# The first floor of a batch moves from VectorE to ScalarE, and both of its products move up in TensorE's order

**Trace summary.** How to read it: one execution, slowest core, us unless ns; L and a number is a source line. 1 busy time by engine, 2 the same in 40 slices (tenths; PEclk the granted TensorE clock), 3 DMA queues, 4 the chain that set the end, 5 groups by cost and what they waited for, 6 DMA issues and landing times. The chain is left out here.

```text
span 935.6 us, 16778 instructions
## 1 busy us (share of the span) xinstructions
PE 626.5 (67%) x5210; PEld 502.6 (54%) x5210; DVE 746.4 (80%) x2356; ACT 585.1 (63%) x868; POOL 565.0 (60%) x1057
## 2 busy tenths in 40 slices
PE   2560148878878888987887897879934501977760
PEld 1330016657656766766766765667834501967750
DVE  5799798999999999999999999996657400566661
ACT  3450697797797797798798788784352100455541
POOL 3180466877877877887888787653243174055554
PEclk9795559999999999999999989989985555999985
DMA  8240001113122112121221211204000053555300
GB/s 257 82 74 17 0 12 35 24 23 47 23 24 46 24 31 39 30 40 24 43 27 24 47 23 23 47 1 118 1 1 0 14 193 116 170 167 153 117 19 13
DMA packets 90631, 50.80 MB, mean 54 GB/s; under 512 B 69403, under 2 KB 82078, under 8 KB 90544
## 3 DMA queue, kind: packets, MB, share of 16 engines
q1 hardware_dynamic: 87728, 43.31, 19.4%
q0 software_dynamic: 2816, 6.43, 1.9%
HBM read 21.12 MB, written 12.35 MB: 36 GB/s over the span
## 5 line engine op out<-in xcount | busy, mean ns | idle before, releaser
L1488 DVE SCALAR_TENSOR_TENSOR za<-za,acb 128x256 f32<-128x256 f32 (+1 forms) x512 | 201.9, 458 | 1.9 <-POOL acb L561 1.9
L1499 DVE CUSTOM_DVE_ANT_0 za<-score,za 128x256 f32<-128x256 f32 (+1 forms) x512 | 148.2, 351 | 3.7 <-issue 1.4
L788 PE MATMUL score<-opd 32*128 32x256 f16 (+1 forms) x1024 | 80.0, 255 | 98.6 <-DVE zb L1466 94.4
L869 PE MATMUL yps<-pt,vone 128*72 128x128 f32 x1024 | 136.2, 291 | 0.0
L869 PEld LDWEIGHTS yps<-pt,vone 128*72 128x72 f32 x1024 | 123.7, 153 | 8.8 <-issue 4.9
L1466 DVE TENSOR_SCALAR zb<-score 128x1024 f32<-128x1024 f32 x96 | 113.7, 1216 | 12.6 <-PE score L788 12.5
L847 PE MATMUL tra<-ident,za 128*128 128x128 f32 x768 | 119.5, 280 | 0.0
L602 POOL TENSOR_TENSOR za<-za,zb 128x1024 f32<-128x1024 f32 x32 | 75.0, 2362 | 72.5 <-ACT zb L1208 40.8
L788 PEld LDWEIGHTS score<-opd 32*128 32x128 f16 x1024 | 30.5, 94 | 142.4 <-DVE zb L1466 120.6
L1208 ACT ACTIVATE zb<-zb 128x1024 f32<-128x1024 f32 x96 | 101.5, 1057 | 3.0
L1171 ACT ACTIVATE za<-za 128x1024 f32<-128x1024 f32 x96 | 101.5, 1062 | 0.0
(11 more groups left out here) (217 smaller groups left out, 1312.0 us busy)
## 6 DMA issues: line engine op xcount, KB each, us to landing
za<-in_w SPq DMA_DIRECT2D x40, 256.0 KB, 2.7
rows_d<-za SPq DMA_DIRECT2D x1, 5280.0 KB, 21.3
za<-rows_d SPq DMA_DIRECT2D x10, 528.0 KB, 3.9
out_x<-zb,za POOLq DMA_INDIRECT x40, 2.5
xin<-in_x SPq DMA_DIRECT2D x1, 512.0 KB, 4.8
opd<-stk SPq DMA_TRANSPOSE x32, 4.5
rows_d<-big,zb POOLq DMA_INDIRECT x32, 2.4
big<-in_wo SPq DMA_DIRECT2D x1, 256.0 KB
```

The lines of the kernel that those rows point to most:

```text
L788: last = nc.tensor.matmul(bank2[:, col:col + width], opd[32 * r:32 * r + 32, par, kind, 0, tt, g, :], opd[32 * r:32 * r + 32, par, kind, 1 ...
L869: last = nc.tensor.matmul(yps[0:YW, col:col + P], vflat[:, par, t, first:first + YW], weights_of(b, k)[:, n, :], start=(k == 0 and n == 0) ...
L1488: last = V.scalar_tensor_tensor(v, v, acb[:, par, tt * H + h:tt * H + h + 1], v, ALU.mult, ALU.mult)
L1499: last = V.tensor_tensor_reduce(out=v, in0=bank2[:, col:col + width], in1=v, scale=1.0, scalar=-3.0e38, op0=ALU.add, op1=ALU.max, accum_ou ...
```

**Timings so far.**

| | before |
|---|---|
| median of 3 runs | 939.02 us (938.0 to 939.21) |
| the profiled execution's own time | 937.34 us |
| its span | 935.6 us |
| TensorE busy | 626.5 us, 67% |
| VectorE busy | 746.4 us, 80% |
| ScalarE busy | 585.1 us, 63% |
| GpSimd busy | 565.0 us, 60% |
| line 1466, VectorE, 96 floors | 113.7 us, 1216 ns each |

**Task.**

```python
inner = -jnp.einsum('bhti,bhsi->bhts', q_hyp[..., :1], k_hyp[..., :1]) + jnp.einsum('bhtd,bhsd->bhts', q_hyp[..., 1:], k_hyp[..., 1:])
mdot = jnp.maximum(-inner, 1.0 + 1e-06)          # the "floor"
dist = jnp.arccosh(mdot)
scores_hyper = -(dist * dist) / curv_k
scores = (1.0 - alpha) * scores_euclid + alpha * scores_hyper
attn = jax.nn.softmax(scores, axis=-1) * spike_mask
```

**Change tried.** ScalarE computes the floor of chunk 0 as relu(x - M_MIN\*HS\*HS), which is lower than before by the constant (M_MIN - 1)\*HS\*HS; the two roots of this chunk add it back in their bias. ScalarE does this for batch s+1 between the log of chunk 3 and the maxima of chunk 4. TensorE makes both first products of the next batch earlier: the first in front of the turn of chunk 3, the second in front of that of chunk 4. VectorE joins its last mix item ahead of `normalise`. Semaphore w_ok now counts the other five floors, wa_ok the first one.

```diff
@@ TensorE
                     if used == "floor":
-                        pe.wait_ge(w_ok, at * NC_ + n + 1)
+                        if n == 0:
+                            pe.wait_ge(wa_ok, at + 1)
+                        else:
+                            pe.wait_ge(w_ok, at * (NC_ - 1) + n)
@@ TensorE, step
                     attend(b, bpar, 1)
+                    produce(s + 1, 1 - par, build, True, 0, free=(s, users[-2]))
                     turn(b, bpar, 3)
-                    produce(s + 1, 1 - par, build, True, 0, free=(s, users[-2]))
                     turn_max(b, bpar, 4)
+                    produce(s + 1, 1 - par, build, True, 1, free=(s, users[-1]))
                     turn(b, bpar, 4)
-                    produce(s + 1, 1 - par, build, True, 1, free=(s, users[-1]))
                     turn_max(b, bpar, 5)
@@ ScalarE, step
-                        act.wait_ge(w_ok, s * NC_ + c + 1)
-                        nc.scalar.activation(za[:, par, c, :], zb[:, c, :], ACT.Sqrt,
+                        low, high = 0.0, 1.0
+                        if c == 0:
+                            act.wait_ge(wa_ok, s + 1)
+                            low, high = edge[:, 1:2], edge[:, 2:3]
+                        else:
+                            act.wait_ge(w_ok, s * (NC_ - 1) + c)
+                        nc.scalar.activation(za[:, par, c, :], zb[:, c, :], ACT.Sqrt, bias=low,
                                              scale=0.5 / (HS * HS)).then_inc(s1_ok, 1)
                         act.wait_ge(s1_ok, s * NC_ + c + 1)
-                        nc.scalar.activation(zb[:, c, :], zb[:, c, :], ACT.Sqrt, bias=1.0,
+                        nc.scalar.activation(zb[:, c, :], zb[:, c, :], ACT.Sqrt, bias=high,
                                              scale=0.5 / (HS * HS)).then_inc(s_ok, 1)
...
                     log(s, par, c)
                     if has_two and c == 1:
                         feature_y(s - 2)
+                    if c == 3 and s + 1 < NB:
+                        floor(s + 1)
                     if has_prev and c < 4:
                         evac_max(s - 1, c + 1)
...
+            def floor(s):
+                act.wait_ge(m_ps, s * NC_ + 1)
+                if s > 0:
+                    act.wait_ge(zp_ok, (s - 1) * ZP + 1)
+                nc.scalar.activation(zb[:, 0, :], score[0][:, :], ACT.Relu, bias=edge[:, 0:1]).then_inc(wa_ok, 1)
...
+            floor(0)
@@ VectorE
+            V.memset(edge[:, 0:1], -M_MIN * HS * HS).then_inc(edge_ok, 1)
+            V.memset(edge[:, 1:2], 0.5 * LEAST / (HS * HS)).then_inc(edge_ok, 1)
+            V.memset(edge[:, 2:3], 1.0 + 0.5 * LEAST / (HS * HS)).then_inc(edge_ok, 1)
...
-                    low(0)
                     low(1)
                     square(b, bpar, 0)
...
                     add_roots(s, par, 5)
+                    top(5)
                     if has_two:
                         normalise(s - 2)
-                    top(5)
                     return
```

More of the change, by code:

```diff
@@ L54, in sandwich @@
     NC_ = len(CHUNKS)
+    LEAST = (M_MIN - 1.0) * HS * HS
     HALVES = 2 * NC_
@@ L117, in sandwich @@
         sc1 = sb("sc1", [P, 4])
+        edge = sb("edge", [P, 3])
         mu = sb("mu", [P, NT])
@@ L276, in sandwich @@
         w_ok = sem("w_ok")
+        wa_ok = sem("wa_ok")
+        edge_ok = sem("edge_ok")
         s1_ok = sem("s1_ok")
@@ L1242, in step @@
                     evac_max(s - 1, 5)
+            def floor(s):
[3 more added lines that the diff above has]
+                nc.scalar.activation(zb[:, 0, :], score[0][:, :], ACT.Relu, bias=edge[:, 0:1]).then_inc(wa_ok, 1)
             lengths_root(1)
             factors(1)
+            act.wait_ge(edge_ok, 3)
+            floor(0)
             act.wait_ge(xs_zero, 16)
@@ L1558, in step @@
                     if kind == "floor":
-                        floor(s, c, score[pos % 2], has_prev)
+                        if c > 0:
+                            floor(s, c, score[pos % 2], has_prev)
                     else:
```

**Effect.** The kernel now needs 2.5% more time.

| | before | after |
|---|---|---|
| median | 938.51 us (936.41 to 939.21, 4 runs) | 961.82 us (959.94 to 963.51, 4 runs) |
| ratio, 95% interval | | 1.0252 (1.0226 to 1.0277) |
| span of the profiled execution | 935.6 us | 961.8 us |
| TensorE busy | 626.5 us | 623.5 us |
| VectorE busy | 746.4 us | 717.0 us |

The kernel became 2.5% slower. VectorE is busy 29.4 us less, and no engine is busy 26 us more. The 16 floors that left VectorE are 113.7 - 94.4 = 19.3 us of that; its 512 squares, whose number didn't change, took 187.5 us instead of 201.9 us. With the new order alone and all floors on VectorE they take 187.5 us too; no run shows why.

The account below looks back on a forecast made before the run. The prediction took a chain of ScalarE and TensorE by turns to bound each step. It took off 1.5 us for TensorE's slack and 1 us at the loop's end, giving 936.6 us, range 928 to 941 us.

Parts of the forecast that it names:

- The sum as I gave it: Whole kernel: 1.5 us off, half the 3 us from TensorE's 0.21 us slack over 14 steps, and 1 us at loop's end.
- A second chain beside VectorE, made of ScalarE and TensorE by turns: Batch loop: ScalarE from chunk 4's maxima to the next step's first turn, then TensorE back to those maxima; closes without VectorE.
- TensorE's work in that chain is the same, so the chain keeps its length: TensorE's stretch, busy 13.71 of 13.92 us at full clock: first product only swaps with a turn; at most 0.21 us lost.
- The relu costs nothing in the gap of 1.58 us in which ScalarE waited for the maxima: ScalarE before chunk 4's maxima: the relu, about 1.06 us, fits the 1.58 us gap, costing and giving nothing.
- 1 us gained at the loop's end: At the loop's end VectorE enters its last scores about 1.4 us early, saving 1 us.
- The way to the other side that I gave: Late relu or second product delaying chunk 4's turn: 0.3 us a step, 4 us in all; slower by over 0.2%: chance 0.12.

**Why the prediction was wrong.**

I had forecast 936.6 us, within 928 to 941 us; 961.82 us were measured, against 938.51 us before. (The sum as I gave it, 939.02 - 1.5 - 1, makes 936.5 us.)

**The main cause.** The change gathers most of TensorE's idle time into one wait of about 5 us directly ahead of the turn of chunk 0, and TensorE comes out of it at half clock in the stretch of the step in which its own work sets the pace: before the change it was busy 13.71 of the 13.92 us that begin there. Granted clock over the 6 us from that turn: 1.00 in the ten steady steps before, 0.50 to 0.78 in every step after. The work from that turn to the next product took 3.48 us before and 6.01 and 6.27 us in two steps after; a step grew from between 34.2 and 34.6 us in that steady part to between 35.7 and 37.3 us (all but the first). With the wait filled by 18 matmuls that compute nothing needed, the clock stayed at 1.00, the step took 34.49 us and the kernel 933.05 us instead of 961.82 us.

**A second chain beside VectorE, made of ScalarE and TensorE by turns, sets the step: right.** VectorE lost a floor of 1.2 us a step and waits for products now. At full clock, with 18 additional matmuls filling the wait in both, the steps of the new order were 34.49 us with the floor on ScalarE, VectorE busy for 31.93 us of them, and 34.31 us with it on VectorE, busy for 32.94 us. The kernel before took 34.29 us on average in its ten steps that began at full clock, with VectorE busy 33.98 us of one of them. So less work on VectorE didn't shorten the step.

**TensorE's work in that chain is the same, so the chain keeps its length: this step failed.** The count of matmuls is the same, but I carried their durations over at full clock. The clock didn't stay there: the work from the turn to the next product, 3.48 us in the forecast's chain, took 6.01 and 6.27 us. I had summed the waits by how long they are and not asked where the time that they free goes. Before the change TensorE waited for VectorE's floors in several pieces of up to 1.4 us, between 6 and 16 us ahead of the turn of chunk 0, and the dip of the clock that followed lay in a stretch with room in it. The trace before shows it: the clock was 0.73 between 443.07 and 449.31 us, and one group of 16 matmul instructions took 3.31 us there instead of 1.97 us.

```profile
437.17 0.39 PE L788 MATMUL score<-opd 32*128 32x256 f16 x4 [0.50 <-DVE zb L1466]
438.30 0.39 PE L788 MATMUL score<-opd 32*128 32x256 f16 x4 [0.74 <-DVE zb L1466]
441.95 0.41 PE L788 MATMUL score<-opd 32*128 32x128 f16 x8 [1.36 <-DVE zb L1466]
444.13 3.31 PE L869 MATMUL yps<-pt,vone 128*72 128x128 f32 x16
```

The turn lost nothing by it, as TensorE still waited 0.44 us for ScalarE afterwards. After the change, in one step of the trace, TensorE was done with its products at 461.9 us and waited until 466.62 us. The slow time moved from ahead of the turn to behind it.

**The relu costs nothing in the gap of 1.58 us in which ScalarE waited for the maxima: right, but the roots were left out.** The relu took 1.12 us, and 0.43 us of the gap remained. The two roots of that chunk now read their bias from memory and take 1.15 us each instead of 1.04 and 1.06 us. By these durations that is an estimated 0.20 us of the chain, and 0.18 us is the difference of the steps at full clock with and without the floor on ScalarE.

**1 us gained at the loop's end: there, but its reason is not shown.** The 14 steps grew by 26.9 us and the spans by 26.2 us. Ahead of these steps the kernel after is 139.50 - 138.72 = 0.8 us slower; behind them it takes 961.8 - 650.38 = 311.4 us instead of 935.6 - 622.70 = 312.9 us, 1.5 us less. No run tells whether VectorE's earlier last scores made that.

**The way to the other side that I gave, a late relu or a second product that holds up the turn of chunk 4, 943 us: the wrong mechanism.** The relu was done before the maxima came; at full clock the new order alone took 34.31 us a step, against 34.29 us on average before, so it held up nothing on balance. The direction came out by another way and with nearly six times the size (23 against 4 us).

**Which part did it.** The order alone, with all floors on VectorE, took 959.56 us, so it suffices. With the second product and the last mix item put back, which leaves the relu and the first product's earlier place, the kernel took 957.67 us, with a wait of 2.6 us and clocks of mostly 0.72 to 0.78. Which of those two makes this wait is open: no run has the relu with the whole old order, or the first product's move alone. The kernel before shows how near it stands to this itself. The 6 us after the turn in four of its steps, early to late:

```profile
208.60:214.60 6.00, 6.00 (x48) 5.08 (x49) 6.00 (x20) 4.07 (x7) 5.15 (x12) 0.76 0.70 90
244.08:250.08 6.00, 6.00 (x61) 5.20 (x62) 6.00 (x20) 4.09 (x8) 5.15 (x12) 1.00 0.48 90
278.28:284.28 6.00, 6.00 (x61) 5.20 (x62) 6.00 (x21) 4.09 (x8) 5.35 (x12) 1.00 0.51 91
312.47:318.47 6.00, 6.00 (x61) 5.20 (x62) 6.00 (x22) 4.09 (x8) 5.18 (x13) 1.00 0.46 87
```

```profile
208.60 0.58 PE L842 MATMUL tra<-mrow,pick 128*128 128x128 bf16 x4 [2.34 <-ACT xin L1178]
244.08 0.38 PE L842 MATMUL tra<-mrow,pick 128*128 128x128 bf16 x4 [2.25 <-ACT xin L1178]
278.28 0.38 PE L842 MATMUL tra<-mrow,pick 128*128 128x128 bf16 x4 [1.93 <-ACT xin L1178]
```

At 208.60 us the wait ahead of the turn was 2.34 us, the clock 0.76, and the step 244.08 - 208.60 = 35.48 us. The next two, with clocks of 1.00, took 34.20 and 34.19 us; the waits ahead of the turns fell from 2.25 to 1.93 and 0.64 us, and the kernel stayed there for seven steps more, until at 587.01 us a wait of 1.43 us and a clock of 0.72 came back. So the length of this one wait doesn't decide alone: the clock stayed at 1.00 behind waits of 2.25 and 1.93 us and was 0.72 behind one of 1.43 us. What else decides, no run isolates. The way from one state to the other I read so: at full clock ScalarE and TensorE are done no later than VectorE, whose lead melts, and so does the wait; a wait that never melts, since VectorE has less to do or the order lets it run further ahead, stays and costs the clock each time. The melting is in the trace; the reason for it is argued and not shown. Nor is it shown that this is why the kernel before spreads from 932 to 946 us, as only one of its executions has a trace here.

The Trainium skill has the rule in "TensorE: Matmul & The Clock Gate", section "What's actually happening": "the default state is throttled, and activity releases the throttle", and its table there has two states, 1.2 and 2.4 GHz. The traces agree: all granted clocks here lie between 0.50 and 1.00, and filling the wait took them to 1.00 over the 6 us behind the turn. Its section "HAM oscillation — how this bites in real kernels" describes a wait that comes back in every turn of a loop and makes the start of each next turn slow; here it is a wait for ScalarE, and it cost about 2 us a step, 36.5 us on average (510.88 / 14) against 34.49 us.

**What to carry to other kernels.**

Where TensorE and another engine hand a chain to each other, ask of each change where TensorE's idle time will lie afterwards, not only how much there is: many short waits ahead of work with room can be worth more than one long wait ahead of work without. A granted clock under 1.00 in a stretch of the profile before is a warning, even where it costs nothing, since a new order can move it onto the path. Before a loss is put down to the instructions that were moved, compare the durations of the same matmuls in both traces; if they differ, fill the wait and see, with a filling shorter than the wait.

**What the runs showed of the hardware.**

- More work made the kernel faster. 18 fp32 matmuls a step, 4.18 us of TensorE's time, brought the changed kernel from 961.82 to 933.05 us. It is then also 0.6% faster than the kernel before (ratio 0.9942, 0.9913 to 0.9972). In the traces, with spans of 931.5 and 935.6 us, the gain lies behind the 14 steps, which took 483.42 us against 483.98 us: the step after them took 27.45 us instead of 30.73 us, and in the kernel before it began at a clock of 0.57. The kernel before with the same matmuls was not run.
- In the kernel with the relu and the first product early, the waits ahead of the turn were 2.2 to 2.6 us in 13 steps in a row, and the clock over the next 6 us was below 1.00 each time, mostly 0.72 to 0.78; in the kernel before it was 1.00 behind a wait of 2.25 us. After waits of about 5 us it went through about 0.63, 0.54, 0.50 and 0.76 and round again, once without the 0.50, with steps of 35.7 to 37.3 us: the same wait doesn't cost the same in each step.
- An activation over 1024 columns with its bias from an SBUF column took 1.148 us, with a constant bias 1.040 us (both line 1217 of the kernel after, medians of 16 and 80). The Trainium skill, "ScalarE: Activation LUTs", section "What ACT_TABLE_LOAD costs", puts about 93 ns on each such operand; the trace agrees, with 108 ns.
